# Feed-forward phases with DMA transposes and engine work in new orders

### Which function is being tuned?

```python
def act_quant(x):
    scale = 127.0 / clip(max(abs(x), axis=-1, keepdims=True), EPS, None)
    return clip(round(x * scale), -128.0, 127.0) / scale
def bitlinear(x, w):
    return einsum('bsd,od->bso', act_quant(x), weight_quant(w))
# first feed-forward, hidden width 1664, no biases
x = x + bitlinear(silu(bitlinear(ln(x), w_gate)) * bitlinear(ln(x), w_up), w_down)
# second, hidden width 2048, each bit_linear with a bias
x = x + bit_linear(silu(bit_linear(ln(x), gate_w, gate_b)) * bit_linear(ln(x), val_w, val_b), out_w, out_b)
```

### What was edited?

Transposes of xq (from the second tile) and hq are issued by SyncE as DMA transposes from SBUF to SBUF; hq in two parts of 6 and 7 (b) or 8 and 8 (d) blocks of 128 columns. The last tile of d still has TensorE turn hq. xqT gets a second buffer; xn and xq_f share one. ScalarE normalises x and y with a bias that GpSimd computes; ScalarE also makes the second half of hq. In d the last product moves a tile later (row n-2 in tile n, between the two halves of gate and up) and its PSUM area changes. Loads of x and orders of work on all engines change. The diff, cut to its core:

```diff
+    skew = crossbar and biased
...
-    x_ln, xn, xq_f = (t.sb(n, [P, D]) for n in ("x_ln", "xn", "xq_f"))
+    x_ln, xn = (t.sb(n, [P, D]) for n in ("x_ln", "xn"))
+    xq_f = xn if crossbar else t.sb("xq_f", [P, D])
     xq = t.sb("xq", [P, D], BF16)
-    xqT = t.sb("xqT", [P, KC, P], BF16)
+    xqTs = [t.sb(f"xqT{i}", [P, KC, P], BF16) for i in range(1 + crossbar)]
+    nbias = t.sb("nbias", [P, 1]) if crossbar else None
...
-    y_ps = y_T if biased else area[1][:, 0:D]
+    y_ps = area[3][:, D:2 * D] if skew else y_T if biased else area[1][:, 0:D]
+    LO = H2 // P
+    def xqT_of(n):
+        return xqTs[n % 2 if crossbar else 0]
...
+        def load_x(n):
+            sp.wait_ge(ln["xn"], n)
+            sp.dma_start(x_ln[:, :], x_t[n]).then_inc(loaded["x"], 16)
+        def turn_x(n):
+            sp.wait_ge(ln["xq"], n + 1)
+            if n > 1:
+                sp.wait_ge(full["up"], 2 * (n - 1))
+            sp.dma_start_transpose(xqT_of(n)[:, :, :], xq[:, :]).then_inc(turned["x"], 16)
+        def turn_hq(n):
+            if n > 0:
+                sp.wait_ge(full["y"], n)
+            sp.wait_ge(hs["hq"], n + 1)
+            sp.dma_start_transpose(hqT[:, 0:LO, :], hq[:, 0:LO * P]).then_inc(turned["lo"], 16)
+            sp.wait_ge(hs["hq1"], n + 1)
+            sp.dma_start_transpose(hqT[:, LO:HC, :], hq[:, LO * P:width]).then_inc(turned["hi"], 16)
+        def crossbar_tile(n, k):
+            front, mid, late, _, prep = parts(k)
+            if n == 0:
+                load_x(2)
+            if not skew and n + 3 < NT:
+                load_x(n + 3)
+            if late:
+                sp.wait_ge(done["ynT"], n - 1)
+                sp.dma_start(d["xnT"][n - 2], ynT[:, :, :]).then_inc(storedT, 16)
+            row = n - 2 if skew else n - 1
+            if 0 <= row < NT:
+                sp.wait_ge(done["y"], row + 1)
+                sp.dma_start(out_t[row], y[:, :]).then_inc(stored, 16)
+            if n == 0 or row >= 0:
+                if row + 1 < NT:
+                    sp.dma_start(x_res[:, :], x_t[max(row + 1, 0)]).then_inc(loaded["res"], 16)
+            if skew and n == NT:
+                sp.wait_ge(done["y"], NT)
+                sp.dma_start(out_t[NT - 1], y[:, :]).then_inc(stored, 16)
+            if n == 0:
+                turn_x(1)
+            if skew and n + 3 < NT:
+                load_x(n + 3)
+            if skew and prep:
+                turn_x(n + 2)
+            if front and not (skew and n == NT - 1):
+                turn_hq(n)
+            if not skew and prep:
+                turn_x(n + 2)
...
+        def crossbar_front(n, k):
+            front, mid, late, _, _ = parts(k)
+            if front:
+                if n > 0:
+                    pe.wait_ge(turned["x"], 16 * n)
+                else:
+                    pe.wait_ge(done["xqT"], 1)
+                for half_no in range(2):
+                    for w, a, name in ((w_gate, 0, "gate"), (w_up, 1, "up")):
+                        if not biased and n == 0 and (half_no, a) != (1, 0):
+                            continue
+                        if n > 0:
+                            pe.wait_ge(done[name], 2 * n - 1 + half_no)
+                        if skew and n > 1 and (half_no, a) == (1, 1):
+                            pe.wait_ge(done["y"], n - 1)
+                        if not biased and n > 1 and (half_no, a) == (0, 1):
+                            pe.wait_ge(done["y"], n - 1)
+                        if not biased and n > 2 and (half_no, a) == (1, 0):
+                            pe.wait_ge(done["ynT"], n - 2)
+                        if half_no == 0 and n == 0:
+                            pe.wait_ge(loaded[name], 16)
+                        if a == 1 and n == 0 and up_free is not None:
+                            pe.wait_ge(up_free[0], up_free[1 + half_no])
+                        products(half_no, w, a, xqT_of(n)).then_inc(full[name], 1)
+                    if skew and half_no == 0 and n > 1:
+                        pe.wait_ge(done["up"], 2 * n)
+                        last_product(n - 2)
+            if late:
+                pe.wait_ge(lny["yn"], n - 1)
+                if front:
+                    pe.wait_ge(done["gate"], 2 * n + 2)
+                else:
+                    pe.wait_ge(done["ynT"], n - 2)
+                rows_T(n)
+        def last_product(row):
+            if row == 0:
+                pe.wait_ge(loaded["down"], 16)
+            if skew and row == NT - 1:
+                pe.wait_ge(done["hqT_lo"], 1)
+            else:
+                pe.wait_ge(turned["lo"], 16 * (row + 1))
+            for c in range(HC):
+                if c == LO:
+                    if skew and row == NT - 1:
+                        pe.wait_ge(done["hqT_hi"], 1)
+                    else:
+                        pe.wait_ge(turned["hi"], 16 * (row + 1))
+                mm = pe.matmul(y_ps, hqT[:, c, :], w_down[:, c, :], start=(c == 0), stop=(c == HC - 1))
+            mm.then_inc(full["y"], 1)
...
+        def crossbar_down(n, k):
+            front, mid, _, _, _ = parts(k)
+            if mid and not skew:
+                if front:
+                    pe.wait_ge(done["up"], 2 * n + 1)
+                else:
+                    pe.wait_ge(done["y"], n - 1)
+                last_product(n - 1)
+            elif mid and not front:
+                pe.wait_ge(done["up"], 2 * n)
+                last_product(n - 2)
+                pe.wait_ge(hs["hq"], n)
+                hq_T(0, 8).then_inc(full["hqT_lo"], 1)
+                pe.wait_ge(hs["hq1"], n)
+                hq_T(8, HC).then_inc(full["hqT"], 1)
+                pe.wait_ge(done["y"], n - 1)
+                last_product(n - 1)
...
+        def normalise_x(n):
+            act.wait_ge(ln["nb"], n + 1)
+            act.wait_ge(ln["xq"], n)
+            act.activation(xn[:, :], x_ln[:, :], ACT.Identity, bias=nbias[:, :], scale=rstd[:, :]).then_inc(ln["xn"], 1)
+        def normalise_y(row):
+            act.wait_ge(lny["nb"], row + 1)
+            if row > 0:
+                act.wait_ge(full["ynT"], row)
+            act.activation(yn[:, :], y[:, :], ACT.Identity, bias=y_nbias[:, :], scale=y_rstd[:, :]).then_inc(lny["yn"], 1)
+        def crossbar_tile(n, k, between):
+            front, mid, late, _, prep = parts(k)
+            if front:
+                if n > 0:
+                    act.wait_ge(hs["prod"] if biased else done["up"], 2 * n)
+                for half_no in range(2):
+                    if biased:
+                        act.wait_ge(done["gate"], 2 * n + half_no + 1)
+                        act.activation(hid(gate, half_no), hid(gate, half_no), ACT.Silu).then_inc(hs["silu"], 1)
+                    else:
+                        act.wait_ge(full["gate"], 2 * n + half_no + 1)
+                        act.wait_ge(ln["dq"], n + 1)
+                        act.activation(hid(gate, half_no), halves(area[2 * half_no]), ACT.Silu, scale=x_dq[:, 0:1]).then_inc(done["gate"], 1)
+                    if half_no == 0 and between is not None:
+                        between()
+                    if skew and prep and half_no == (0 if n else 1):
+                        normalise_x(n + 2)
+                    if not skew and half_no == 0 and 1 <= n < NT - 1:
+                        quantise_x(n + 1, 2)
+            if skew and prep:
+                quantise_x(n + 2, 2)
+            if late:
+                normalise_y(n - 2)
+            if not skew and prep:
+                normalise_x(n + 2)
+            if late:
+                if n > 2:
+                    act.wait_ge(storedT, 16 * (n - 2))
+                act.wait_ge(full["ynT"], n - 1)
+                act.copy(flat(ynT), y_T).then_inc(done["ynT"], 1)
+            if front:
+                act.wait_ge(hs["inv"], n + 1)
+                for half_no in range(2):
+                    act.activation(hid(h, half_no), hid(h, half_no), ACT.Identity, bias=magic, scale=h_inv[:, :]).then_inc(hs["hq_f"], 1)
+                if not (skew and n == NT - 1):
+                    act.wait_ge(hs["hq_f"], 2 * n + 2)
+                    if n > 0:
+                        act.wait_ge(turned["hi"], 16 * n)
+                    act.activation(hid(hq, 1), hid(h, 1), ACT.Identity, bias=minus_magic).then_inc(hs["hq1"], 1)
+            if skew and mid and not front:
+                act.wait_ge(full["hqT_lo"], 1)
+                act.wait_ge(full["y"], NT - 1)
+                act.copy(hqT[:, 0:8, :].rearrange("p a b -> p (a b)"), area[0][:, :].bitcast(BF16)[:, 0:1024]).then_inc(done["hqT_lo"], 1)
+                act.wait_ge(full["hqT"], 1)
+                act.copy(hqT[:, 8:HC, :].rearrange("p a b -> p (a b)"),
+                         area[0][:, :].bitcast(BF16)[:, 1024:HC * P]).then_inc(done["hqT_hi"], 1)
...
+            if crossbar:
+                nb = nbias if chain is ln else y_nbias
+                pool.wait_ge(chain["rstd"], n)
```

(198 more changed lines are left out.)

3 lines of the change are left out of this document (2 added, 1 removed).

### Where does the old version spend its time?

How to read it: one execution, slowest core, us unless ns; L and a number is a source line. 1 busy time by engine, 2 the same in 40 slices (tenths; PEclk the granted TensorE clock), 3 DMA queues, 4 the chain that set the end, 5 groups by cost and what they waited for, 6 DMA issues and landing times.

```text
span 1751.5 us, 29464 instructions
## 1 busy us (share of the span) xinstructions
PE 1670.3 (95%) x9988; PEld 1352.9 (77%) x9988; DVE 1283.5 (73%) x2805; ACT 1043.4 (60%) x2094; POOL 835.9 (48%) x870
## 2 busy tenths in 40 slices
PE   7999999899888999999999999999999999889997
PEld 6999999655456888988889888888888888744443
DVE  4333666488677687797878878778787777789996
ACT  4654555366566566675656656656576565556665
POOL 1111111255466546365453644635546354358886
PEclk9999999899998999999999999999999999899999
DMA  8754666522443211214212123131223311232121
GB/s 291 280 233 188 239 248 259 212 90 96 141 135 137 85 61 53 92 49 152 66 61 84 49 86 133 49 97 48 74 71 121 97 48 64 87 132 73 55 73 43
DMA packets 94082, 203.67 MB, mean 116 GB/s; under 512 B 8336, under 2 KB 42128, under 8 KB 89616
## 3 DMA queue, kind: packets, MB, share of 16 engines
q1 hardware_dynamic: 93968, 202.22, 33.0%
HBM read 157.23 MB, written 44.96 MB: 115 GB/s over the span
## 4 chain that ended last, share of the span: by engine, by line
PE 52%; DVE 7%; POOL 6%; issue 3%; ACT 1%; DVEq 0%; POOLq 0%
PE c_A L65 17%; PE c_D L65 8%; PE c_C L65 5%; PE c_B L65 5%; PE c_B L1468 3%; POOL d_h L1067 2%; PE c_C L1468 2%; PE c_C L1459 2%; PE c_D L1459 2%; PE d_ps L882 2%; PE c_A L1459 2%; PE c_B L1459 1%; DVE d_up L1136 1%; POOL d_x_res L1074 1%; DVE d_gate L1133 1%
## 5 line engine op out<-in xcount | busy, mean ns | idle before, releaser
L1635 ACT ACTIVATE c_probs<-c_probs,c_n_bias,c_q_scale 128x384 f32<-128x384 f32 (+1 forms) x256 | 192.5, 754 | 173.8 <-DVE c_n_bias L1903 172.0
L1774 POOL TENSOR_TENSOR c_k_sse<-c_k_ss,c_consts 128x2 f32<-128x2 f32 x64 | 12.5, 195 | 444.1 <-DVE c_k_ss L1858 444.0
L1914 DVE TENSOR_SCALAR c_probs<-c_probs,c_p_inv 128x384 f32<-128x384 f32 (+1 forms) x256 | 104.7, 452 | 4.6
L65 PE MATMUL c_D<-c_wq_hi,c_xnT_hi 128*128 128x512 f32 x256 | 105.8, 413 | 0.0
L65 PE MATMUL c_D<-c_wq_hi,c_xnT_lo 128*128 128x512 f32 x256 | 100.5, 392 | 0.0
L65 PE MATMUL c_D<-c_wq_lo,c_xnT_hi 128*128 128x512 f32 x256 | 99.8, 390 | 0.0
L1854 DVE TENSOR_TENSOR c_oT_lo<-c_A,c_oT_hi 128x512 fp32r<-128x512 f32 x64 | 44.2, 691 | 73.6 <-ACT c_oT_hi L1649 73.4
L65 PE MATMUL c_A<-c_probsT_hi,c_v_hi 128*128 128x512 f32 x224 | 89.5, 399 | 0.0
L65 PE MATMUL c_A<-c_probsT_lo,c_v_hi 128*128 128x512 f32 x224 | 89.0, 397 | 0.0
L65 PE MATMUL c_A<-c_probsT_hi,c_v_lo 128*128 128x512 f32 x224 | 88.9, 397 | 0.0
L1762 POOL TENSOR_TENSOR c_q_rows<-c_q_a,c_q_b 128x512 f32<-128x512 f32 x64 | 82.9, 1295 | 6.9 <-POOL c_q_b L1758 3.8
(11 more groups left out here) (301 smaller groups left out, 5866.9 us busy)
## 6 DMA issues: line engine op xcount, KB each, us to landing
a_ffn_raw<-in_ffn_w SPq DMA_DIRECT2D x8, 3072.0 KB, 17.2
a_ffn_raw<-in_ffn_w SPq DMA_DIRECT2D x8, 2496.0 KB, 10.7
c_raw_xn<-xnT SPq DMA_DIRECT2D x64, 256.0 KB, 3.3
c_raw_ctx<-in_ctxT SPq DMA_DIRECT2D x32, 512.0 KB, 4.8
c_x_res<-xw SPq DMA_DIRECT2D x32, 512.0 KB, 3.7
xw<-c_y SPq DMA_DIRECT2D x32, 512.0 KB, 3.2
ffn_ternary<-a_ffn_out SPq DMA_DIRECT2D x4, 1536.0 KB, 15.2
ffn_ternary<-a_ffn_out SPq DMA_DIRECT2D x4, 1248.0 KB, 8.1
```

Source lines behind the costliest of these rows:

```text
L65: mm = pe.matmul(out, a, b, start=(k == 0), stop=(k == n - 1))
L1635: ins = act.activation(probs[:, u, j, 0:kb * P], probs[:, u, j, 0:kb * P], ACT.Exp, bias=n_bias[:, u, j:j + 1], scale=q_scale[:, u // 2, h ...
L1914: ins = dve.tensor_scalar(row, row, p_inv[:, u, j:j + 1], None, ALU.mult)
```

### What were the times without the change?

| | |
|---|---|
| measured time | 1755.67 us, median of 3 (1752.79 to 1757.34) |
| profiled execution | 1753.26 us, span 1751.5 us |
| TensorE busy | 1670.3 us, 95% |
| VectorE busy | 1283.5 us, 73% |
| ScalarE busy | 1043.4 us, 60% |
| GpSimd busy | 835.9 us, 48% |
| mean granted TensorE clock | 0.986 |
| tile to tile, phase b | 11.42 us (ScalarE's first copies to hqT start from 350.9 to 522.2 us, 16 tiles) |
| tile to tile, phase d | 12.15 us (the same, from 1559.2 to 1741.4 us) |
| TensorE busy, 400 to 514 us (b) | 100.0 of 114 us |
| TensorE, VectorE busy, 1600 to 1721 us (d) | 114.2, 109.8 of 121 us |

### What was predicted before the run?

It took TensorE to bound the first feed-forward phase and a ring through GpSimd the second. From 1755.7 us, less 11 (second) and 20 (first), it gave about 1725 us, range 1706 to 1762.

### Did it help?

Run time stayed within half a per cent, down by 0.24%.

The changed kernel takes 1750.13 us (median of 19 runs, 1746.50 to 1753.48) and the kernel before 1753.88 us in the same runs: a ratio of 0.9976, with a 95% interval of 0.9968 to 0.9983. It is faster by about 4 us, where 31 us were forecast.

A forecast was written before the change was run, and what follows sets the result against it.

The forecast's parts named there:

- GpSimd's ring: Second feed-forward phase: a loop of GpSimd, VectorE and ScalarE work sets the tile, 12.0 of 12.15 us, falling to about 11.3.
- VectorE keeps about 10.4 us: Second feed-forward phase: VectorE's work per tile after the change, about 10.4 us, below the 11.3 us taken for the tile.
- the skewed end: End of the second feed-forward phase: a charge of 2 us against the 13 us gained over 15 tiles.
- TensorE is the ring, it loses 17 transposes, 10.1 us a tile: First feed-forward phase: TensorE, busy 10.0 us and waiting 1.1 a tile, loses 1.24 us; 1.3 us x 15 = 20 us.
- The rival: Transposing transfers slow and one after another, 6 us a half: tiles of 15.6 and 14.8 us, 1,858 us; slower: 0.20.
- Two in a row just fit: Second feed-forward phase: two 256 KB halves of hq, 3.3 us per plain copy, within about 6 us before GpSimd needs the buffer.

### Why was the prediction wrong?

The forecast was 1725 us, 31 us below the time before: 20 us from the first feed-forward phase and 11 from the second. The kernel took 1750.1 against 1753.9 us. The first phase brought 13 us in the traces, and the second lost 6.6.

- **Main cause: VectorE in the second phase.** The forecast took GpSimd's ring as the limit there (12.0 of 12.15 us a tile, going to 11.3) and gave VectorE 10.4 us. In the new order the operation that makes the two dequantisation factors of x, two elements wide, runs while GpSimd makes a product, and ends only when that ends: 1.47 us instead of 0.22. All of it lies on VectorE's in-order path, and steady tiles went from 12.3 to 12.47 us. With that one operation written as two of one element, tiles were 11.62 us apart and the kernel took 1735.5 us, ratio 0.9896 (0.9879 to 0.9912): the one operation cost 0.85 us a tile, 10.3 us of the second phase in the trace and about 14 us by the ratios. The failed step is "VectorE keeps about 10.4 us": its durations were taken as they stood beside an idle GpSimd, and one of them came to stand beside a busy one. In the kernel with the operation split VectorE was busy 10.5 us a tile, so the rest of that term was right. "SBUF — State Buffer", section "SBUF: two separate sides", of the Trainium skill says that VectorE and GpSimd share a port pair which whoever starts first holds for its whole instruction, when the VectorE operation is of a kind that uses both ports. The trace agrees: the operation ended at most 0.04 us after GpSimd's product in all 15 tiles where one was running, and where it began 0.3 us nearer to the product's end, in the kernel that adds y first, it was 0.3 us shorter.

- **The ring was mis-drawn too, at a smaller price.** With the operation split, steady tiles went from 12.3 to 11.62 us, 0.7 us where 0.85 were forecast. The forecast added up GpSimd's, VectorE's and ScalarE's work. In the timeline of that kernel the way round a tile also leads through TensorE: y on VectorE, then TensorE's product with w_up into the area that y has left (the forecast has no such link), its eviction, GpSimd's product, the maximum, the scale and the next input's moments, and the next tile's first evictions. This path is read from one tile's rows; apart from y's place no link of it was moved.

- **Start of the second phase, left out.** The forecast charged 2 us for the skewed end, which cost 0.2, and nothing for the start, which cost 4.5. VectorE waited 2.5 us for the load of x(2) and GpSimd stood behind it, so the first product began 7.5 us after the first eviction of gate, where before it was 3.0. With the two waits moved behind the products the second phase was 3.1 us shorter in the trace (1743.9 us in all, an interval that touches that of the changed kernel).

- **First phase: the right work removed, but the term too large.** "TensorE is the ring, it loses 17 transposes, 10.1 us a tile" gave 20 us, 1.3 us for each of 15 tiles. In steady tiles 0.89 came: 10.59 to 9.70 us. There TensorE's busy time fell by about 1.1 us a tile, and its idle time rose by 0.2. The 11.42 us that the forecast started from is a mean with slow tiles in it. The last six, beside the next phase's first work, were 12.4 us each before and 10.8 after, and gained more than forecast, while the second tile came 2.8 us later behind the first than before. There the transpose had left TensorE's queue for SyncE's, where it stood behind a load that waited for ScalarE, and TensorE waited 8.9 us for it. With the transpose issued ahead of that load the next phase began 4.1 us earlier in the trace (1747.6 us in all, an interval that overlaps that of the changed kernel). What sets the 9.70 us of the steady tiles was not tried.

- **The rival did not happen.** Slow transposes were given 6 us a half. Their median to landing was 3.2 us (second phase) and 3.5 us (first), like the plain 256 KB copy that the forecast took as its bound. The slowest in the first phase took 6.7 us, and TensorE waited 4.2 us in all for transposed hq there. "Two in a row just fit" was not what mattered: two of 3.3 us would fill 6.6 us and not 6, but the second was issued 1.3 us after the first and they overlapped. "DMA: Bandwidth & Descriptors", section "Rules for kernel authors", of the Trainium skill says to use the hardware transpose, issued from SP (SyncE) or ACT (ScalarE). Here all were issued by SyncE, and no run tries another way.

- **The other reading of the trace, wrong in size.** TensorE waited 26.8 us in the second phase for y, whose area the product needs, 1.96 us in each steady tile. With y added first on VectorE tiles were 0.42 us shorter and the kernel took 1741.5 us. That is what was left of VectorE's 0.63 us of idle time and the 0.3 us of the shorter two-element operation, after a new wait of 0.5 us for GpSimd's product.

The three repairs together (split operation, first tile's order, early transpose) took 1730.9 us, ratio 0.9863 (0.9846 to 0.9879): 20 of the 27 us between forecast and result are these three. The rest is the too small estimate of the ring in the second phase, some 0.15 us a tile or 2 to 3 us, and what stays open in the first, where 0.4 us a steady tile are missing.

### What carries over to other kernels?

When work moves between engines, list for every short VectorE operation which GpSimd instruction runs at that moment in the new order: a duration of 0.2 us holds only where it was measured. Then draw the ring through the engines' program orders instead of summing busy time, and do it for the first tile as well, where a load waits in front of work that could go. A long wait on the busiest engine need not be worth its length; move the operation that ends it before believing it. And take a phase's tile time from its steady tiles, apart from the first and last ones: a mean over all hides where a change can gain.

### What did the runs show of the hardware that was not expected?

- A VectorE tensor-scalar on 128x2 fp32 elements took 1.46 us (median) beside a GpSimd tensor-tensor, and ended at most 0.04 us after it; two on 128x1 took 0.20 us each beside the same instruction. Reductions of 128x1024 and evictions from PSUM beside it kept their 1.2 and 1.28 us.
- A DMA transpose of 128x1024 bf16 from SBUF to SBUF held SyncE's queue 1.23 to 1.33 us and landed in 3.1 to 3.4 us in the second phase; one of 128x512 held it 1.2 us and landed in 2.4 (median). In the first phase, with the DMA engines busier, transposes of 768 and 896 columns held the queue up to 2.5 us and landed in up to 6.7. The plain issues beside them held it 0.34 to 0.57 us. The packets of the whole kernel went from 94,082 to 169,734, and the DMA engines' share in the middle of phase b from 0.39 to 0.80.
